# A relational graph layer: PE fetches a fourth tile of the second half in three of four turns, and the loops go over four turns

## The chip, the cores and the metric

The kernel runs on one core of a Trainium2 chip. The metric is the device time of one execution in microseconds; the median of several executions is compared. Engines are named as in the profile: PE multiplies matrices (PEld is its loading of weights), DVE and ACT work on vectors, POOL issues gathers here, SP issues plain transfers.

## What is computed

A graph layer with 16 relations, then a residual and a layer norm, over 3125 nodes of 64 features and 103,125 edges sorted by their target `dst`:

```python
h = feat[src]
def step(m, rw):
    r, w_r = rw
    mask = jnp.where(etypes == r, 1.0, 0.0).astype(h.dtype)
    return m + mask[:, None] * (h @ w_r), None
m, _ = jax.lax.scan(step, m0, (jnp.arange(n_rels), weight))
out = jax.ops.segment_sum(m, dst, num_segments=feat.shape[0])
x = _layernorm(x + out, axis=-1)
```

## The kernel before

The edges are cut into tiles of 128, 13 tiles to a group, 62 groups. A **turn** i (0 to 30) takes two groups, u = 0 and u = 1. For each group the kernel needs the feature rows of its 13 x 128 sources (`rows`), multiplies them by one-hot matrices of target and relation (`onehot`, made by DVE) into `agg` in PSUM (`aggregate`, L785), and once per turn multiplies `agg` by the weights into `rel` (`relate`, L810), which DVE adds to the output. Features are carried as three bfloat16 parts, so that a product with a one-hot matrix is exact.

The rows come in two ways. POOL gathers most tiles from memory by an indirect DMA each (`fetch`, L323). The first tiles of a group PE fetches itself (`fetch_own`, L755): for each of 25 blocks of 125 nodes it multiplies a selection matrix (`pick`, 0 or 1 where an edge's source is that node) by the block's features `xp`, 25 products a tile, into `own`; ACT copies `own` to `rows` (`take_pair`, L433). The picks of 20 blocks come from DVE (L531), those of 5 from ACT in two passes (`act_picks`, L408); both compare a narrowed copy of the source indices (`src_h`, L384), which SP had spread over the partitions.

How many tiles PE fetches stands in `own_count` (L207): four of u = 0 in every turn; of u = 1 four in odd turns and three (`FEWER`) in even ones, where POOL's extra gather (L334) brings the fourth. `cut_width` (L220) makes the picks of u = 1 as wide as they are needed, 3 x 172 = 516 for four tiles or 384 for three. In turn 0 PE fetches nothing of u = 1.

Every engine has its own program and waits for the others by semaphores; there is no scheduler, the order is that of the code. PE's turn i is: `fetch_own(i, 1)`, `relate(i - 1)`, `aggregate(i, 0)`, a transpose of `rel`, `fetch_own(i + 1, 0)`, `aggregate(i, 1)`. So a turn has a first half, from the products of u = 1, and a second, from those of u = 0 for the turn after. POOL gathers for (i, u) once `aggregate(i - 1, u)` has left `rows` free and ACT has written the indices. The picks for (i + 1, 1) are made in the second half of turn i.

`group_loop` (L196) writes out turns 0 and 1, then loops on the engine itself (`Fori`) over pairs of turns, fourteen rounds for turns 2 to 29, and writes out turn 30. The argument `odd` tells the two turns of a round apart.

Of the kernel before, what the change touches and what calls it, by code (L numbers as in the profile page):

```python
# [5 lines left out]
def gnn_resnorm(nc, x, src, dst, etype, weight, out):  # L6
# [18 lines left out]
    P = 128  # L25
    GT = 13
    OWN = (4, 4)
    FEWER = 3
    LATE = GT - 3
# [46 lines left out]
    with ctx:  # L76
# [119 lines left out]
        def group_loop(eng, body, first=0, last=LAST + 1):  # L196

            assert LAST % 2 == 0
            for i in range(first, 2):
                body(i, i % 2 == 1)  # L200
            with eng.Fori(1, LAST // 2) as k:
                body(k * 2, False)
                body(k * 2 + 1, True)
            if last > LAST:
                body(LAST, False)

        def own_count(u, odd):  # L207

            return OWN[u] if u == 0 or odd else FEWER

# [9 lines left out]
        def cut_width(u, odd):  # L220

            return CUTW[u] if own_count(u, odd) == OWN[u] else FEWER * P // CUT

# [26 lines left out]
        def _(sp):  # L250
# [31 lines left out]
            def turn(i, odd):  # L282
                spread_sources(i, 0)
                spread_sources(i, 1)
# [18 lines left out]
        def _(pool):  # L303
# [19 lines left out]
            def fetch(i, u, odd):  # L323
# [9 lines left out]
                if own_count(u, odd) == FEWER:  # L333
# [8 lines left out]
            def turn(i, odd):  # L342
                fetch(i, 0, odd)
                fetch(i, 1, odd)
# [12 lines left out]
        def _(act):  # L357
# [26 lines left out]
            def narrow_sources(i, u, odd):  # L384
# [4 lines left out]
                w = cut_width(u, odd)  # L389
                act.activation(src_h[u][:, :, 0:w], src_b[u][0:NP, 0:CUT * w].rearrange("p (c w) -> p c w", c=CUT), ACT.Copy, bias=-float(MID)).then_inc(src_h_ready[u], 1)  # L390
# [17 lines left out]
            def act_picks(i, u, part, odd):  # L408
# [12 lines left out]
                if part < 2:  # L421
                    for b in range(b0, b1):
                        last = act.activation(away[:, b, 0:CUT * cut_width(u, odd)].rearrange("p (c w) -> p c w", c=CUT), src_h[u][:, :, 0:cut_width(u, odd)], ACT.Abs,  # L423
                                              bias=node_neg[:, VPICK + b:VPICK + b + 1])
                    last.then_inc(away_ready, 1)
                else:
                    act.wait_ge(away_ready, part - 1 if is_first(i) else i * 4 + (2 * u + part - 3))
                    for b in range(b0, b1):
                        last = act.activation(pick[u][:, VPICK + b, 0:CUT * cut_width(u, odd)], away[:, b, 0:CUT * cut_width(u, odd)], ACT.Relu, bias=one[:, :], scale=-1.0)  # L429
# [3 lines left out]
            def take_pair(i, u, k, odd):  # L433
# [3 lines left out]
                n = min(2, own_count(u, odd) - 2 * k)  # L437
# [11 lines left out]
            narrow_sources(0, 0, False)  # L449
            act.wait_ge(const_set, 5)  # L450
            act_picks(0, 0, 0, False)
            act_picks(0, 0, 1, False)
            group_indices(0, 1)
            act_picks(0, 0, 2, False)
            act_picks(0, 0, 3, False)
# [4 lines left out]
            narrow_sources(1, 0, True)  # L460
            act_picks(1, 0, 0, True)
            take_pair(0, 0, 0, False)
            act_picks(1, 0, 1, True)
            take_pair(0, 0, 1, False)
# [7 lines left out]
            def turn(i, odd, more=True):  # L472
                if more and not is_first(i):
                    narrow_sources(i + 1, 0, not odd)
                if not is_first(i):
                    take_agg(i - 1, 1)
                if more and not is_first(i):
                    act_picks(i + 1, 0, 0, not odd)
                if has_own(i, 1):
                    take_pair(i, 1, 0, odd)  # L480
                if more and not is_first(i):
                    act_picks(i + 1, 0, 1, not odd)
                if has_own(i, 1):
                    take_pair(i, 1, 1, odd)
                if more:
                    act_picks(i + 1, 0, 2, not odd)
                if not is_first(i):
                    take_rel(i - 1)
                if more:
                    act_picks(i + 1, 0, 3, not odd)  # L490
                    group_indices(i + 1, 0)
                if more:
                    narrow_sources(i + 1, 1, not odd)
                take_agg(i, 0)
                if more:
                    act_picks(i + 1, 1, 0, not odd)
                    take_pair(i + 1, 0, 0, not odd)
                    act_picks(i + 1, 1, 1, not odd)
                    act_picks(i + 1, 1, 2, not odd)
                    take_pair(i + 1, 0, 1, not odd)  # L500
                    act_picks(i + 1, 1, 3, not odd)
                    group_indices(i + 1, 1)
            group_loop(act, turn, last=LAST)
            turn(LAST, False, more=False)
# [24 lines left out]
        def _(dve):  # L529
            v = nc.vector  # L530
            def picks(i, u, odd):  # L531
# [4 lines left out]
                for b in range(VPICK):  # L536
                    v.tensor_scalar(pick[u][:, b, 0:CUT * cut_width(u, odd)], src_h[u][:, :, 0:cut_width(u, odd)], node[:, b:b + 1], None, ALU.is_equal).then_inc(pick_ready[u], 1)  # L537
# [26 lines left out]
            picks(0, 0, False)  # L564
# [31 lines left out]
            picks(1, 0, True)  # L596
# [54 lines left out]
            def turn(i, odd, more=True):  # L651
                if is_first(i):
                    pass
                elif more:
                    picks(i + 1, 0, not odd)
# [8 lines left out]
                if more:  # L664
                    picks(i + 1, 1, not odd)
# [7 lines left out]
            turn(LAST, False, more=False)  # L673
# [70 lines left out]
        def _(pe):  # L744
# [10 lines left out]
            def fetch_own(i, u, odd):  # L755
# [12 lines left out]
                for h in range(own_count(u, odd)):  # L768
# [8 lines left out]
                    if h == 1 or h == own_count(u, odd) - 1:  # L777
# [7 lines left out]
            def aggregate(i, u, odd, at):  # L785
# [41 lines left out]
            fetch_own(0, 0, False)  # L827
# [17 lines left out]
            def turn(i, odd, more=True):  # L845
                if has_own(i, 1):
                    fetch_own(i, 1, odd)
                if is_first(i):
                    pe.wait_ge(par_in, 16)
                    aggregate(i, 0, odd, window_starts(i, 0))  # L850
                    fetch_own(i + 1, 0, not odd)
                    aggregate(i, 1, odd, window_starts(i, 1))
# [3 lines left out]
                aggregate(i, 0, odd, window_starts(i, 0))  # L856
                turn_rel(i - 1)
                if more:
                    fetch_own(i + 1, 0, not odd)
                else:  # L860
                    transpose_x(0, 3)
                aggregate(i, 1, odd, window_starts(i, 1))
# [5 lines left out]
            turn(LAST, False, more=False)  # L868
# [62 lines left out]
```

## Time and profile before

| | |
|---|---|
| median of 3 executions | 1331.49 us (1329.45 to 1337.53) |
| the profiled execution | 1334.55 us, span 1332.7 us |
| mean granted clock of PE | 0.785 |
| busy share of the span | PE 68%, weight loads 60%, DVE 49%, ACT 47%, POOL 41% |
| DMA | 58.93 MB, 44 GB/s over the span |

The span goes from the first to the last instruction of the core. Busy shares are means over the run; which engine is waited for has to be read turn by turn. In the rows below a line's first numbers are start and length in microseconds, L766 and the like are lines of the kernel, "own<-xp,pick" names output and inputs, and the bracket gives the idle time ahead of it and what ended that; "issue" is a wait that the profile cannot put down to anything.

### The profile page before, as it was taken

The numbers are of one execution on the slowest core, as the hardware profiler recorded it, in microseconds if no ns is written. First come the engines' busy times: TensorE is split into PE (matmuls) and PEld (weight loads), VectorE is DVE, ScalarE is ACT, GpSimd is POOL, SyncE is SP. The second block draws the span as 40 slices with busy tenths as digits, with TensorE's granted clock in tenths as the row PEclk, the third lists the DMA queues.
The fourth block names the chain that finished last, engine by engine and source line by source line (L and its number), as shares of the span: only waits on it lengthen the run. The fifth ranks groups of instructions, "written<-read, shape, count | busy, mean of one in ns | idle before, by whom it ended". The sixth has DMA issues, their size and how long they took to land.

```text
span 1332.7 us, 25286 instructions
## 1 busy us (share of the span) xinstructions
PE 907.0 (68%) x8746; PEld 800.5 (60%) x8747; DVE 656.4 (49%) x2201; ACT 628.6 (47%) x1217; POOL 552.5 (41%) x591
## 2 busy tenths in 40 slices
PE   4586675766767667676676757676676767667676
PEld 3475565755657557565665646665575756556575
DVE  6744635446355363544635355354544455353544
ACT  5554453644535445354453535444463535545442
POOL 4634534345344343433435344343534344353441
PEclk9687877878878687786877877677877788686886
DMA  6211211111111111111112111111111111111111
GB/s 160 59 41 40 51 32 49 38 41 49 38 43 41 37 47 39 43 41 37 47 32 51 34 45 43 34 45 34 51 39 39 39 39 45 34 49 38 35 28 35
DMA packets 29901, 58.93 MB, mean 44 GB/s; under 512 B 11656, under 2 KB 11906, under 8 KB 29882
## 3 DMA queue, kind: packets, MB, share of 16 engines
q0 software_dynamic: 18464, 37.85, 11.0%
q1 hardware_dynamic: 11110, 20.02, 5.5%
q10 hardware_dynamic: 308, 0.80, 0.3%
q8 instruction: 12, 0.20, 0.1%
q14 instruction: 7, 0.06, 0.0%
HBM read 56.23 MB, written 2.40 MB: 44 GB/s over the span
## 4 chain that ended last, share of the span: by engine, by line
PE 66%; issue 29%; DVE 2%; ACT 1%; DMA 1%; ACTq 0%; DVEq 0%
PE own L766 49%; PE agg L804 11%; PE rel L817 6%; DVE pick L537 1%; DMA x_sb<-in_x 1%; ACT pick L429 1%; PE own L914 0%; PE rel L824 0%; DVE outT L646 0%; PE own L842 0%; DVE onehot L604 0%; DVE x_sb L680 0%; ACT rows L439 0%; ACT idx L375 0%; DVE sqsum L736 0%
## 5 line engine op out<-in xcount | busy, mean ns | idle before, releaser
L766 PE MATMUL own<-xp,pick 125*128 125x192 bf16 x5725 | 655.7, 272 | 379.6 <-issue 367.9
L766 PEld LDWEIGHTS own<-xp,pick 125*128 125x128 bf16 x5725 | 545.4, 108 | 478.1 <-issue 461.6
L338 POOL DMA_INDIRECT rows<-x_parts,gidx x558 | 528.9, 948 | 612.1 <-ACT gidx L382 246.1
L537 DVE TENSOR_SCALAR pick<-src_h,node 125x516 bf16<-125x516 f16 (+1 forms) x1220 | 459.4, 456 | 292.0 <-ACT src_h L390 289.6
L438 ACT ACTIVATE rows<-own 128x384 bf16<-128x384 f32 x122 | 57.4, 470 | 644.0 <-remote 568.6
L621 DVE TENSOR_TENSOR outT<-outT,rel 64x32 f32 x124 | 22.3, 180 | 358.3 <-PE rel L824 345.9
L423 ACT ACTIVATE away<-src_h,node_neg 125x516 bf16<-125x516 f16 (+1 forms) x305 | 192.4, 693 | 12.0 <-PE own L766 10.4
L429 ACT ACTIVATE pick<-away,one 125x516 bf16<-125x516 bf16 (+1 forms) x305 | 192.0, 696 | 0.0
L804 PE MATMUL agg<-onehot,rows 128*128 128x112 bf16 x2418 | 168.4, 243 | 18.7 <-DVE onehot L604 10.6
L804 PEld LDWEIGHTS agg<-onehot,rows 128*128 128x128 bf16 x2418 | 164.4, 118 | 20.9 <-issue 20.5
L604 DVE TENSOR_SCALAR onehot<-ramp,krel 128x112 bf16<-128x112 bf16 x806 | 148.8, 261 | 5.4 <-PE agg L804 5.4
L817 PE MATMUL rel<-w_pair,aggT 128*128 128x64 f32 x496 | 86.5, 343 | 9.2 <-issue 9.1
L817 PEld LDWEIGHTS rel<-w_pair,aggT 128*128 128x128 f32 x496 | 84.1, 261 | 13.8 <-issue 13.7
L402 ACT ACTIVATE aggT<-agg 64x512 f32<-64x512 f32 x124 | 73.0, 589 | 20.8 <-PE agg L804 12.3
L334 POOL DMA_INDIRECT rows<-x_parts,gidx x16 | 15.1, 942 | 136.1 <-PE agg L804 74.6
L394 ACT ACTIVATE agg<-zeros 128x1024 f32<-128x1024 bf16 x64 | 65.8, 1028 | 2.0
L390 ACT ACTIVATE src_h<-src_b 125x516 f16<-125x516 int32 (+1 forms) x61 | 36.6, 600 | 0.0
L439 ACT ACTIVATE rows<-own 128x128 bf16<-128x128 f32 x122 | 32.4, 266 | 0.0
L382 ACT ACTIVATE gidx<-idx 128x13 int32 (+1 forms) x62 | 13.0, 209 | 0.0
L824 PE MATMUL rel<-ident,rel_rows 128*64 128x128 f32 x31 | 9.5, 307 | 0.4 <-ACT rel_rows L446 0.4
L446 ACT ACTIVATE rel_rows<-rel 128x64 f32<-128x64 f32 x31 | 7.0, 226 | 5.8 <-PE rel L817 4.4
L747 PE MATMUL own<-ident,src_f 62*128 62x62 f32 x13 | 1.6, 313 | 9.3 <-DVE src_f L550 9.3
(67 smaller groups left out, 84.8 us busy)
## 6 DMA issues: line engine op xcount, KB each, us to landing
src_b<-in_src SPq DMA_DIRECT2D x61, 258.0 KB
rows<-x_parts,gidx POOLq DMA_INDIRECT x577
x_parts<-xp SPq DMA_DIRECT2D x1, 728.0 KB
x_parts<-xp SPq DMA_DIRECT2D x1, 672.0 KB
out<-x_sb SPq DMA_DIRECT2D x2, 224.0 KB
x_sb<-in_x ACTq DMA_DIRECT2D x1, 364.0 KB
x_sb<-in_x ACTq DMA_DIRECT2D x1, 336.0 KB
src_i<-in_src SPq DMA_DIRECT2D x1, 312.0 KB
```

What stands on the lines that cost most here:

```text
L338: pool.indirect_dma_start(rows[:, u, j, :], None, x_parts, bass.IndirectOffsetOnAxis(ap=gidx[:, u, j:j + 1], axis=0)).then_inc(rows_in[u] ...
L390: act.activation(src_h[u][:, :, 0:w], src_b[u][0:NP, 0:CUT * w].rearrange("p (c w) -> p c w", c=CUT), ACT.Copy, bias=-float(MID)).then_inc ...
L394: act.activation(agg[u][:, :, :], zeros[:, :].rearrange("p (h k) -> p h k", h=2), ACT.Copy).then_inc(agg_copied[u], 1)
L402: act.activation(aggT[q * D:(q + 1) * D, :, u, :], agg[u][q * D:(q + 1) * D, :, :].rearrange("d h (n r two) -> d r (h n) two", r=RQ, two=2 ...
L423: last = act.activation(away[:, b, 0:CUT * cut_width(u, odd)].rearrange("p (c w) -> p c w", c=CUT), src_h[u][:, :, 0:cut_width(u, odd)], A ...
L429: last = act.activation(pick[u][:, VPICK + b, 0:CUT * cut_width(u, odd)], away[:, b, 0:CUT * cut_width(u, odd)], ACT.Relu, bias=one[:, :], ...
L438: act.activation(rows[:, u, 2 * k:2 * k + n, 0:SPLIT * D], pair[:, 0:n, 0:SPLIT * D], ACT.Copy).then_inc(own_rows[u], 1)
L537: v.tensor_scalar(pick[u][:, b, 0:CUT * cut_width(u, odd)], src_h[u][:, :, 0:cut_width(u, odd)], node[:, b:b + 1], None, ALU.is_equal).the ...
L604: last = v.tensor_scalar(onehot[:, u, j, :], ramp[:, :, 0:R], krel[:, bass.ds(i * (2 * GT) + (u * GT + j), 1)], None, ALU.is_equal)
L766: return nc.tensor.matmul(own_slot(u, h), pick[u][:, b, h * P:(h + 1) * P], xp[:, b, 0:SPLIT, :].rearrange("p s d -> p (s d)"), start=(b = ...
L804: last = nc.tensor.matmul(agg[u][:, int(j >= HALF[1]), bass.ds(at[j], KEYS)], rows[:, u, j, s * D:(s + 2) * D], onehot[:, u, j, :], start= ...
L817: last = nc.tensor.matmul(rel[:, 0:D], aggT[:, q, :, :].rearrange("d u n -> d (u n)"), w_pair[:, q, :], start=(q == 0), stop=(q == RQ - 1))
```

## The change

`odd` becomes `kind`, the turn's number modulo four (`CYCLE`). `own_count` gives three tiles of u = 1 where the kind is 0 and four elsewhere, so turns 2, 6, 10, 14, 18, 22, 26 and 30 go from three to four; turns 4, 8, ..., 28 keep three. The loops go over four turns instead of two, seven rounds for turns 2 to 29. All else in the diff hands `kind` down in place of `odd`.

```diff
+    CYCLE = 4
...
         def group_loop(eng, body, first=0, last=LAST + 1):
 
-            assert LAST % 2 == 0
+            assert LAST % CYCLE == 2
             for i in range(first, 2):
-                body(i, i % 2 == 1)
-            with eng.Fori(1, LAST // 2) as k:
-                body(k * 2, False)
-                body(k * 2 + 1, True)
+                body(i, i)
+            with eng.Fori(0, LAST // CYCLE) as k:
+                for n in range(2, CYCLE + 2):
+                    body(k * CYCLE + n, n % CYCLE)
             if last > LAST:
-                body(LAST, False)
-
-        def own_count(u, odd):
-
-            return OWN[u] if u == 0 or odd else FEWER
+                body(LAST, LAST % CYCLE)
+
+        def own_count(u, kind):
+
+            return FEWER if u == 1 and kind == 0 else OWN[u]
+
+        def next_kind(kind):
+            return (kind + 1) % CYCLE
...
-                    if j == FEWER and own_count(u, odd) == FEWER:
-                        pe.wait_ge(fourth_in, (i // 2 + 1) * 16 if isinstance(i, int) else (i + 2) * 8)
+                    if j == FEWER and own_count(u, kind) == FEWER:
+                        pe.wait_ge(fourth_in, (i // CYCLE + 1) * 16 if isinstance(i, int) else i * (16 // CYCLE) + 16)
```

On PE the loop's body begins with turn 2. Before, its first products are two tiles and one (25 products a tile); ISA rows set registers.

```order
L201 UNCONDITIONAL_BRANCH
L201 ISA
L762 ISA
L766 MATMUL own<-xp,pick 128x192 x50
L770 ISA
L766 MATMUL own<-xp,pick 128x192 x25
L813 ISA
L817 MATMUL rel<-w_pair,aggT 128x64 x8
```

After, at the same place:

```order
L202 UNCONDITIONAL_BRANCH
L202 ISA
L766 ISA
L770 MATMUL own<-xp,pick 128x192 x50
L774 ISA
L770 MATMUL own<-xp,pick 128x192 x50
L817 ISA
L821 MATMUL rel<-w_pair,aggT 128x64 x8
```

The second row of products has 50 instead of 25, and the rest stands as it stood.

On POOL the loop's body before, two turns; each DMA is one gather, L334 the extra one of u = 1.

```order
L201 UNCONDITIONAL_BRANCH
L201 ISA
L326 REGISTER_ALU
L338 DMA rows<-x_parts,gidx 128x256 x9
L334 DMA rows<-x_parts,gidx 128x256
L338 DMA rows<-x_parts,gidx 128x256 x9
L326 REGISTER_ALU
L338 DMA rows<-x_parts,gidx 128x256 x18
L201 REGISTER_ALU
L201 COMPARE_AND_BRANCH
```

And after, four turns; L338 is now the extra gather and L342 the others.

```order
L330 REGISTER_ALU
L342 DMA rows<-x_parts,gidx 128x256 x18
L330 REGISTER_ALU
L342 DMA rows<-x_parts,gidx 128x256 x18
L330 REGISTER_ALU
L342 DMA rows<-x_parts,gidx 128x256 x9
L338 DMA rows<-x_parts,gidx 128x256
L342 DMA rows<-x_parts,gidx 128x256 x9
L330 REGISTER_ALU
L342 DMA rows<-x_parts,gidx 128x256 x18
L202 REGISTER_ALU
L202 COMPARE_AND_BRANCH
```

The extra gather has moved from the first turn of a pair to the third of four, and the body is twice as long, on POOL as on every other engine.

## Rows read from the trace of the kernel before

**Rows 1.** The page, parts 1, 3 and 4: engines, a DMA queue, the last chain.

```profile
PE 907.0 (68%) x8746; PEld 800.5 (60%) x8747; DVE 656.4 (49%) x2201; ACT 628.6 (47%) x1217; POOL 552.5 (41%) x591
...
q8 instruction: 12, 0.20, 0.1%
...
PE 66%; issue 29%; DVE 2%; ACT 1%; DMA 1%; ACTq 0%; DVEq 0%
```

**Rows 2.** Timeline of PE, first half of turn 14: start, length, line, operation, count.

```profile
613.57 5.70 PE L766 MATMUL own<-xp,pick 125*128 125x192 bf16 x67
...
628.48 3.66 PE L817 MATMUL rel<-w_pair,aggT 128*128 128x64 f32 x16 [0.40 <-issue]
631.94 3.85 PE L804 MATMUL agg<-onehot,rows 128*128 128x112 bf16 x39
```

**Rows 3.** Timeline of PE, first half of turn 15.

```profile
656.20 5.52 PE L766 MATMUL own<-xp,pick 125*128 125x192 bf16 x65 [0.71 <-issue]
...
669.69 4.33 PE L766 MATMUL own<-xp,pick 125*128 125x192 bf16 x28 [0.40 <-issue]
673.86 1.92 PE L817 MATMUL rel<-w_pair,aggT 128*128 128x64 f32 x16
```

**Rows 4.** Timeline of POOL, turn 14: its first and last gather.

```profile
614.35 0.94 POOL L334 DMA_INDIRECT rows<-x_parts,gidx  x1 [9.70 <-PE agg L804]
...
625.59 0.94 POOL L338 DMA_INDIRECT rows<-x_parts,gidx  x1 [0.30 <-issue]
```

**Rows 5.** Windows of the half-turns: length, busy by engine, clock, DMA; sums of 14.

```profile
282.39:300.37 17.98, 12.44 (x132) 11.06 (x132) 10.19 (x33) 10.25 (x21) 9.44 (x10) 0.84 0.19 51
...
sum 302.68, PE 203.37 PEld 182.72 DVE 141.74 ACT 144.84 POOL 132.07; mean PE 14.53 PEld 13.05 DVE 10.12 ACT 10.35 POOL 9.43
...
sum 307.84, PE 219.67 PEld 195.62 DVE 142.65 ACT 146.38 POOL 118.91; mean PE 15.69 PEld 13.97 DVE 10.19 ACT 10.46 POOL 8.49
...
sum 285.42, PE 194.55 PEld 170.50 DVE 152.14 ACT 138.95 POOL 118.92; mean PE 13.90 PEld 12.18 DVE 10.87 ACT 9.92 POOL 8.49
...
sum 282.04, PE 194.60 PEld 170.28 DVE 137.51 ACT 129.17 POOL 118.88; mean PE 13.90 PEld 12.16 DVE 9.82 ACT 9.23 POOL 8.49
```

**Rows 6.** Groups by shape, the picks on DVE: total and mean ns.

```profile
L537 DVE TENSOR_SCALAR pick<-src_h,node 125x516 bf16<-125x516 f16 x920 | 362.0, 473 | 292.0 <-ACT src_h L390 289.6 <-PE own L766 2.5
...
L537 DVE TENSOR_SCALAR pick<-src_h,node 125x384 bf16<-125x384 f16 x300 | 97.4, 403 | 0.0
```

**Rows 7.** Waits of DVE, whole run: total us, times, longest.

```profile
DVE pick L537 <- ACT src_h L390: 289.6, 30, 11.7
```

**Rows 8.** Timeline of ACT, end of turn 14.

```profile
654.15 1.95 ACT L429 ACTIVATE pick<-away,one 125x516 bf16<-125x516 bf16 x3
```

**Rows 9.** Timeline of PE, turn 30.

```profile
1291.24 6.35 PE L766 MATMUL own<-xp,pick 125*128 125x192 bf16 x75 [0.38 <-issue]
...
1306.16 3.54 PE L804 MATMUL agg<-onehot,rows 128*128 128x112 bf16 x36 [0.45 <-issue]
```

**Rows 10.** DMA queues: packets, MB, share of 16 engines, in three stretches.

```profile
q8 instruction: 6, 0.10, 0.3%
...
q0 software_dynamic: 15264, 31.29, 11.2%
q1 hardware_dynamic: 7200, 13.21, 4.2%
...
q8 instruction: 1, 0.02, 6.2%
```

**Rows 11.** Windows: the stretch of those six packets, and the loop's first round.

```profile
57.33:177.34 120.01, 84.16 (x844) 74.43 (x843) 58.41 (x201) 57.75 (x114) 49.86 (x54) 0.81 0.16 42
113.26:197.41 84.15, 57.26 (x565) 50.43 (x566) 40.71 (x140) 39.81 (x79) 34.92 (x37) 0.80 0.16 42
```

**Rows 12.** PE's branches at the loop's end and at L247: ns, first to last.

```profile
L201 PEldq COMPARE_BRANCH  x14: 76/208/252, 196.4 to 1289.9; - x14
...
L247 PEldq COMPARE_BRANCH  x1: 337/337/337, 1318.6 to 1318.6; - x1
```

More of the change, by code:

```diff
@@ L280, in _, with turn @@
                     sp.dma_start(pv[p0:p1, b0:b1, :], xp[p0:p1, b0:b1, :, :].rearrange("p b s d -> p b (s d)")).then_inc(parts_out, 16)
-            def turn(i, odd):
+            def turn(i, kind):
                 spread_sources(i, 0)
@@ L321, in _, with fetch @@
             pool.wait_ge(parts_out, 64)
-            def fetch(i, u, odd):
+            def fetch(i, u, kind):
                 if not is_first(i):
@@ L340, in fetch, with turn @@
                         bass.IndirectOffsetOnAxis(ap=gidx[:, u, j:j + 1], axis=0)).then_inc(rows_in[u] if j < LATE else late_in[u], 16)
-            def turn(i, odd):
-                fetch(i, 0, odd)
-                fetch(i, 1, odd)
+            def turn(i, kind):
+                fetch(i, 0, kind)
+                fetch(i, 1, kind)
             group_loop(pool, turn)
@@ L406, in take_agg, with act_picks @@
                 clear_agg(u)
-            def act_picks(i, u, part, odd):
+            def act_picks(i, u, part, kind):
                 if part == 0:
@@ L422, in act_picks @@
                     for b in range(b0, b1):
-                        last = act.activation(away[:, b, 0:CUT * cut_width(u, odd)].rearrange("p (c w) -> p c w", c=CUT), src_h[u][:, :, 0:cut_width(u, odd)], ACT.Abs,
+                        last = act.activation(away[:, b, 0:CUT * cut_width(u, kind)].rearrange("p (c w) -> p c w", c=CUT), src_h[u][:, :, 0:cut_width(u, kind)], ACT.Abs,
                                               bias=node_neg[:, VPICK + b:VPICK + b + 1])
@@ L470, in _, with turn @@
             clear_agg(1)
-            def turn(i, odd, more=True):
+            def turn(i, kind, more=True):
                 if more and not is_first(i):
-                    narrow_sources(i + 1, 0, not odd)
+                    narrow_sources(i + 1, 0, next_kind(kind))
                 if not is_first(i):
@@ L530, in _, with picks @@
             v = nc.vector
-            def picks(i, u, odd):
+            def picks(i, u, kind):
                 dve.wait_ge(src_h_ready[u], own_turns(i, u) + 1)
@@ L649, in _, with turn @@
             dve.wait_ge(out_zeroed, 1)
-            def turn(i, odd, more=True):
+            def turn(i, kind, more=True):
                 if is_first(i):
@@ L654, in turn @@
                 elif more:
-                    picks(i + 1, 0, not odd)
+                    picks(i + 1, 0, next_kind(kind))
                 else:
@@ L664, in turn @@
                 if more:
-                    picks(i + 1, 1, not odd)
+                    picks(i + 1, 1, next_kind(kind))
                     onehots(i + 1, 0)
@@ L753, in _, with fetch_own @@
             edge_transposes(src_f, own[0:2], srcT_done)
-            def fetch_own(i, u, odd):
+            def fetch_own(i, u, kind):
                 if not is_first(i):
@@ L767, in product @@
                                             xp[:, b, 0:SPLIT, :].rearrange("p s d -> p (s d)"), start=(b == 0), stop=(b == NB - 1))
-                for h in range(own_count(u, odd)):
+                for h in range(own_count(u, kind)):
                     if u == 1 and h == 2:
@@ L843, in transpose_x, with turn @@
                     last.then_inc(xT_done, 1)
-            def turn(i, odd, more=True):
+            def turn(i, kind, more=True):
                 if has_own(i, 1):
-                    fetch_own(i, 1, odd)
+                    fetch_own(i, 1, kind)
                 if is_first(i):
                     pe.wait_ge(par_in, 16)
-                    aggregate(i, 0, odd, window_starts(i, 0))
-                    fetch_own(i + 1, 0, not odd)
-                    aggregate(i, 1, odd, window_starts(i, 1))
+                    aggregate(i, 0, kind, window_starts(i, 0))
+                    fetch_own(i + 1, 0, next_kind(kind))
+                    aggregate(i, 1, kind, window_starts(i, 1))
                     pe.wait_ge(w_centered, 2)
@@ L867, in _ @@
             group_loop(pe, turn, last=LAST)
-            turn(LAST, False, more=False)
+            turn(LAST, LAST % CYCLE, more=False)
             with go_general(pe):
```

84 lines of the change are left out of this document (42 added, 42 removed).

## The prediction, made before the changed kernel ran

> **What bounds the kernel now.** I read the page first: PE is busy 68% of the span, the chain that ends last runs 66% on PE and 29% on "issue", and no other engine has more than 2% of it [rows 1]. So the question is what a turn costs PE, and a turn falls into two halves: the first begins with the products of u = 1 (`fetch_own(i, 1)`), the second with those of u = 0 for the next turn.
>
> The timeline of two neighbouring first halves shows the shape of it. Turn 14 fetches three tiles by PE (75 products): 67 products run in 5.70 us, or 0.085 us each, then the other eight take until 628 [rows 2]. Turn 15 fetches four (100 products): 65 fast ones in 5.52 us, a slow stretch until 669.69, then the last 28 in 4.33 us [rows 3]. The slow stretch belongs to POOL's gathers: in turn 14 the first of ten is issued at 614.35, the last at 625.59 and done at 626.53, a pitch of 1.25 us [rows 4], and PE is free again at 628.48, 1.95 us later. In turn 15, with nine gathers, PE is free 13.5 us after it began; in turn 14 after 14.9 us. What holds PE there no row says; for the sum it is enough that the stretch ends with the gathers and that one gather less ends it about 1.25 us sooner.
>
> After the slow stretch of turn 14 PE goes on slowly: 3.66 us for the 16 matmuls of `rel` and 3.85 us for the 39 of `agg` [rows 2]. In turn 15 the 28 leftover products come first, and `rel` then takes 1.92 us [rows 3].
>
> **The change, part by part.** Turns 2, 6, ..., 26 (seven, in the loop) and turn 30 (after it) go from three tiles to four; the turns divisible by four keep three. Per changed turn PE gets 25 more products, POOL one gather less, and the picks for u = 1 become 516 wide instead of 384.
>
> *A changed turn in the loop.* The kernel before holds fourteen turns of each kind, so the cost is read from it and not built up. First halves with three tiles: 302.68 us for 14, mean 21.62; with four: 307.84, mean 21.99 [rows 5]. The added products at 0.085 us (2.1 us) are thus nearly paid by the shorter slow stretch and the faster `rel` and `agg`: +0.37. The wider picks lie in the second half before. On DVE they cost 20 x (473 - 403) = 1.4 us [rows 6], covered by the 289.6 us in 30 waits, 9.7 us each on average, in which DVE waits for `src_h` [rows 7]; without that cover they would cost 1.4 us a turn. On ACT they are not quite covered: its last three picks run from 654.15 to 656.10, and PE's next products start at 656.20 [rows 3, 8]. Second halves ahead of a four-tile turn take 285.42 / 14 = 20.39 us, ahead of a three-tile turn 282.04 / 14 = 20.15 [rows 5]: +0.24. Together +0.61, for seven turns **+4.3 us**. Bounds: without the one odd three-tile half of 17.98 us [rows 5] the mean of the other thirteen is 21.90, which leaves +0.33 a turn or +2.3; +1.0 a turn, or +7, is as far as the scatter of such halves allows. Two changed turns now follow each other's kind (four tiles, then picks for four); that pairing does not stand in the trace, but the ACT work of the two halves is parted by the waits for the slow stretch, so I add nothing.
>
> *Turn 30.* Here the kernel before had luck: 75 products ran from 1291.24 in 6.35 us, all before the slow stretch, and `agg` was done at 1306.16 + 3.54 = 1309.70 [rows 9], 18.46 us after the start. With four tiles it is one gather shorter (-1.25) and 25 products longer (+2.1 at the fast pace), +0.9 at least; at the mean of four-tile halves it would be +3.5. I take **+2.7**, with the 0.24 for its picks in it.
>
> *The loop's body.* All loops go over four turns instead of two, so their code doubles. PE's instructions are fetched in blocks: between 57.33 and 177.33 us six packets on the instruction queue q8 [rows 10] stand against 844 matmuls and 843 weight loads [rows 11], some 240 to 280 instructions a block, as a seventh packet may lie on the edge. A round of the loop before is 565 matmuls and 566 loads [rows 11], 4.0 to 4.7 blocks; the new one is twice that and 50 more, some 2,310, or 8.3 to 9.6 blocks, without the register instructions. From 197 to 1280 us no packet goes over q8, only q0 and q1 move [rows 10]: the body of two turns stays where it is. Whether one of four turns stays too, no row can show. If it doesn't, each of six jumps back (seven rounds, the last falls through) waits for a block, and blocks are fetched again all through the round.
>
> What a jump then costs: PE's only long jump forward in the trace is at 1318.6 us, and a q8 packet runs from 1319.66 on, 6.2% of 16 engines for 1.42 us, so 1.41 us long [rows 10, 12]: the block lies there 2.4 us after the jump. At the end of a round before, the branch is recorded at 196.4 us [rows 12] and the next products start at 197.41 [rows 11], 1.0 us later. So the start would slip by 1.4 us, or by 2.2 if the 0.8 us from branch to product comes on top: I take 1.8. It is lost in full: gathers and slow stretch are where they were, and some 20 products that no longer fit ahead of it run behind it. 6 x 1.8 = **+10.8 us**. Lower bound 0 (code stays, or the jump is hidden); upper bound 4 us a jump (a second block behind the first), +24. The blocks fetched in line cost nothing: the first round before, which still fetched its code, took 84.15 us [rows 11], and the mean round is (302.68 + 307.84 + 285.42 + 282.04) / 14 = 84.14 [rows 5].
>
> The Trainium skill, "Runtime: NRT & Kernel Launch", section "Instruction fetch mechanics", says that PE's instruction memory is 128 KiB or 2,048 instructions, refilled in blocks of 16 KiB, and that a taken branch to a block that is not held waits for its fetch. By that the new body would not be held, and the sum is the one with the +10.8. The same section says that only two blocks are held at a time; by that the kernel before would fetch in every round too and the change would add nothing here, which the empty q8 between 197 and 1280 us speaks against.
>
> DVE's, ACT's and POOL's bodies double as well. DVE's jump lies ahead of the long waits for `src_h` [rows 7], so a late block there is hidden; ACT's lies ahead of `src_h` itself and is in the upper bound.
>
> **The sum.** +4.3 + 2.7 + 10.8 = +17.8 us. The profiled execution took 1334.55 us, 3.06 above the median of the three runs, 1331.49. 1334.55 + 17.8 = 1352.4, on the median's scale **1349 us**, 1.3% slower.
>
> **The rivals.** *The doubled code stays held.* For it: nothing in the trace shows a limit. Against it: PE's twelve blocks [rows 1] come one by one as they are reached, six of them in those 120 us, and not all at the start. Then +7.0: 1338 us, within 1%.
>
> *The slow stretch comes late in the changed halves, and they get faster.* In the half of 17.98 us [rows 5], and in turn 30 [rows 9], PE got through all its products before the slow stretch. If a changed half ran so, it would take 17.98 + 2.1 - 1.25 = 18.8 us instead of 21.62; with the 0.24 that is -2.5 a turn, -20 for eight: 1311 us. The point from which it decides: PE must start over 100 products before the stretch begins, where turn 15 got to 65. Against it: the four-tile halves average 21.99, so it does not go that way in them.
>
> *Every fetched block stalls PE.* Nine blocks in seven rounds, 63 times half of the 1.41 us: +44 more, about 1393 us. Against it is the first round's 84.15 us.
>
> That the change does not do what it says is ruled out by the order of the instructions above: 50 and 50 products where 50 and 25 stood.
>
> **How the numbers follow.** Forecast (code fetched anew, a slip per jump): 0.63. Code held: 0.27. Faster halves: 0.05. Stalls at every block: 0.05. The predicted time is the forecast's, 1349. The lower end takes in the held code with the small terms, 1331.5 + 2.3 + 0.9 = 1335, and a little below; the upper end the large ones, 1331.5 + 7 + 3.7 + 24 = 1366. About 1%, 13 us, is what a measurement of this kernel can tell from no change. Slower by over 1% means over 1344.8: three quarters of the forecast's share and all of the stalls, 0.53; faster 0.05; the rest, 0.42, within 1%.
>
> **What would show it.** In the profile after: some 60 to 70 packets on q8 in all and a steady trickle between 200 and 1280 us if the code is fetched anew, 17 or so in the first 300 us and at the end if it is held; the start of the first products after each branch about 2.8 us behind the branch instead of 1.0; 5,925 products in all and eight gathers fewer; first halves near 22.0 us and second ones near 20.4 in the changed turns; the last turn's `agg` 2 to 3 us later. The forecast is wrong if q8 stays empty in the loop, if the jump costs nothing though q8 is busy, or if two four-tile turns in a row run differently from single ones.

## The result, and the profile after

| | before | after |
|---|---|---|
| median | 1331.53 us | 1340.20 us |
| the profiled execution, its span | 1334.55, 1332.7 us | 1337.7, 1335.9 us |

The ratio is 1.0062, with a 95% interval of 1.0043 to 1.0080: the change costs about 8.2 us, 0.6%. The forecast, 1349 us, was 17.5 us above the median before. The direction came out as forecast, the size did not: less than half.

Line numbers have moved by four: L770 are PE's own products, L821 `rel`, L808 `agg`, L342 the gathers, L202 the loop. The page first: PE, the queue that brings its instructions, and the last chain, which answer to [rows 1].

```profile
PE 910.3 (68%) x8946; PEld 801.3 (60%) x8947; DVE 667.1 (50%) x2201; ACT 639.0 (48%) x1217; POOL 545.7 (41%) x583
...
q8 instruction: 83, 1.36, 0.4%
...
PE 63%; issue 30%; ACT 4%; DVE 2%; another core or an unknown queue 1%; DMA 1%; ACTq 0%; DVEq 0%
```

PE has its 200 products more and POOL its eight gathers fewer, as the change says. q8 has 83 packets where it had 12. The DMA queues between 197 and 1280 us (packets, MB, share of 16 engines) show where they lie; there [rows 10] had only q0 and q1.

```profile
q0 software_dynamic: 15104, 30.96, 11.2%
q1 hardware_dynamic: 7200, 13.21, 4.0%
q8 instruction: 70, 1.15, 0.4%
q14 instruction: 33, 0.27, 0.1%
```

Seventy packets of q8 run inside the loop: PE's body of four turns is not kept from round to round, that of two was. (q14 carries code of other engines; their branches at the loop's end last 40 to 72 ns in both kernels, so none of them waits in the branch as PE does.) PE's branches at the loop's end (ns least, median, most; first and last start) answer to [rows 12]:

```profile
L202 PEldq COMPARE_BRANCH  x7: 83/3383/3710, 279.2 to 1290.0; - x7
```

Six of the seven jump back and last 3.3 to 3.7 us, where the longest lasted 0.25; the seventh falls through in 0.083. What PE does behind the first of them stands in its timeline from the end of turn 5 on, and answers to [rows 3] (four tiles, no jump):

```profile
278.73 1.54 PE L808 MATMUL agg<-onehot,rows 128*128 128x112 bf16 x22
282.94 6.09 PE L770 MATMUL own<-xp,pick 125*128 125x192 bf16 x53 [2.67 <-issue]
...
293.77 4.97 PE L770 MATMUL own<-xp,pick 125*128 125x192 bf16 x43 [0.39 <-issue]
298.58 1.92 PE L821 MATMUL rel<-w_pair,aggT 128*128 128x64 f32 x16
300.35 2.08 PE L808 MATMUL agg<-onehot,rows 128*128 128x112 bf16 x39
```

The branch begins at 279.2 and the products at 282.94, 3.7 us later instead of 1.0: the slip is 2.7 us. But look at the other end of the slow stretch. It is over at 293.77, 10.8 us after PE's start, and not 13.5 as in [rows 3]. POOL's timeline, its first and last gather of this half and the first of the next, tells why:

```profile
281.04 0.94 POOL L342 DMA_INDIRECT rows<-x_parts,gidx  x1 [9.20 <-PE agg L808]
...
291.04 0.94 POOL L342 DMA_INDIRECT rows<-x_parts,gidx  x1 [0.30 <-issue]
303.47 0.94 POOL L342 DMA_INDIRECT rows<-x_parts,gidx  x1 [11.49 <-ACT gidx L386]
```

The gathers began 1.9 us *ahead* of PE's late start (in turn 14 of before it is 0.8 us behind it [rows 2, 4]). They wait for the `agg` that stands ahead of the jump, and not for anything behind it. The last one is done at 291.98, and the stretch ends 1.8 us later, as it did in turn 14 of before (1.95): it ends by the gathers, and not by PE's start. Ahead of it PE got through 53 products instead of 65, and behind it 43 ran instead of 28: fifteen more, yet 4.97 us instead of 4.33. The whole half takes 19.9 us instead of 21.8.

The windows from the start of a second half to the end of the first half behind it sum this up (length, busy by engine). After, the six pairs with a jump in the middle (turns 5 and 6, ..., 25 and 26), and the seven pairs where a jump used to be and now is none (turns 3 and 4, ..., 27 and 28):

```profile
sum 255.19, PE 179.26 PEld 160.41 DVE 126.71 ACT 124.80 POOL 101.92; mean PE 29.88 PEld 26.74 DVE 21.12 ACT 20.80 POOL 16.99
...
sum 290.01, PE 193.41 PEld 170.81 DVE 137.58 ACT 135.99 POOL 125.54; mean PE 27.63 PEld 24.40 DVE 19.65 ACT 19.43 POOL 17.93
```

And before, the thirteen pairs around its jumps, then the fourteen pairs that go into a four-tile half without one:

```profile
sum 543.63, PE 370.60 PEld 328.73 DVE 255.54 ACT 254.48 POOL 233.03; mean PE 28.51 PEld 25.29 DVE 19.66 ACT 19.58 POOL 17.93
...
sum 593.26, PE 414.22 PEld 366.12 DVE 294.79 ACT 285.33 POOL 237.83; mean PE 29.59 PEld 26.15 DVE 21.06 ACT 20.38 POOL 16.99
```

A pair with a jump and four tiles takes 255.19 / 6 = 42.5 us, where such a pair without a jump took 593.26 / 14 = 42.4. Two more profiles of the changed kernel (its repeats below) give 43.2 and 43.3. That is 0.1 to 0.9 us more than before's pairs; against the four-tile pairs without a jump in the same three profiles (42.3, 42.0 and 42.0 us) it is 0.3 to 1.3 us. So of its slip of 2.7 a jump nets 1.3 us at most. Split in two, the six pairs above show where it goes: the second halves with the jump take 138.79 / 6 = 23.1 us, 2.5 to 2.9 more than the others ahead of four tiles (20.2 and 20.7), and the first halves behind them 19.4 instead of 21.8, 2.4 less.

A pair that lost its jump takes 290.01 / 7 = 41.4 us instead of 543.63 / 13 = 41.8. That 0.4 us is no more than a hint: before's thirteen range from 38.8 to 43.3 us, and the profiled execution of before lies 3.0 us above its median, that of after 2.5 below its own.

Last, turn 30, which answers to [rows 9]:

```profile
1290.88 6.10 PE L770 MATMUL own<-xp,pick 125*128 125x192 bf16 x72
...
1303.75 2.47 PE L770 MATMUL own<-xp,pick 125*128 125x192 bf16 x13 [0.40 <-issue]
1306.01 3.57 PE L821 MATMUL rel<-w_pair,aggT 128*128 128x64 f32 x16
1309.37 3.85 PE L808 MATMUL agg<-onehot,rows 128*128 128x112 bf16 x39
```

`agg` ends at 1313.22, 22.3 us after the start instead of 18.5: +3.9. Twenty-eight of the hundred products did not get through ahead of the slow stretch, and `rel` and `agg` ran at their slow pace.

### The profile page after: what moved, and what is told of

It reads as the page before. It is cut to its first block, busy times and chain, and to the rows that moved or that the text cites. A ratio compares the mean times of both kernels' runs of the same rounds, so it can differ in the third digit from the quotient of the medians.

```text
span 1335.9 us, 25517 instructions
## 1 busy us (share of the span) xinstructions
PE 910.3 (68%) x8946; PEld 801.3 (60%) x8947; DVE 667.1 (50%) x2201; ACT 639.0 (48%) x1217; POOL 545.7 (41%) x583
## 4 chain that ended last, share of the span: by engine, by line
PE 63%; issue 30%; ACT 4%; DVE 2%; another core or an unknown queue 1%; DMA 1%; ACTq 0%; DVEq 0%
PE own L770 50%; PE agg L808 8%; PE rel L821 4%; ACT pick L433 2%; DMA x_sb<-in_x 1%; DVE pick L541 1%; DVE outT L650 0%; ACT away L427 0%; PE own L918 0%; ACT rows L443 0%; PE rel L828 0%; DVE x_sb L684 0%; ACT rows L442 0%; DVE outT L625 0%
## 5 line engine op out<-in xcount | busy, mean ns | idle before, releaser
L770 PE MATMUL own<-xp,pick 125*128 125x192 bf16 x5925 | 688.8, 275 | 395.4 <-issue 384.0
L770 PEld LDWEIGHTS own<-xp,pick 125*128 125x128 bf16 x5925 | 575.2, 109 | 498.8 <-issue 481.3
L342 POOL DMA_INDIRECT rows<-x_parts,gidx x558 | 528.9, 948 | 690.0 <-ACT gidx L386 417.2
L541 DVE TENSOR_SCALAR pick<-src_h,node 125x516 bf16<-125x516 f16 (+1 forms) x1220 | 470.4, 465 | 290.2 <-ACT src_h L394 287.3
L427 ACT ACTIVATE away<-src_h,node_neg 125x516 bf16<-125x516 f16 (+1 forms) x305 | 196.8, 708 | 12.4 <-PE own L770 10.8
L625 DVE TENSOR_TENSOR outT<-outT,rel 64x32 f32 x124 | 22.3, 180 | 353.5 <-PE rel L828 341.1
L433 ACT ACTIVATE pick<-away,one 125x516 bf16<-125x516 bf16 (+1 forms) x305 | 196.3, 710 | 0.0
L808 PE MATMUL agg<-onehot,rows 128*128 128x112 bf16 x2418 | 148.1, 228 | 9.3 <-issue 9.3
L808 PEld LDWEIGHTS agg<-onehot,rows 128*128 128x128 bf16 x2418 | 145.3, 108 | 9.8 <-issue 9.4
L821 PEld LDWEIGHTS rel<-w_pair,aggT 128*128 128x128 f32 x496 | 73.5, 234 | 7.1 <-issue 7.0
L821 PE MATMUL rel<-w_pair,aggT 128*128 128x64 f32 x496 | 75.0, 315 | 3.2 <-issue 3.2
L338 POOL DMA_INDIRECT rows<-x_parts,gidx x8 | 7.5, 942 | 63.4 <-ACT gidx L386 63.1
```

The costliest lines, as they stand in the source:

```text
L342: pool.indirect_dma_start(rows[:, u, j, :], None, x_parts, bass.IndirectOffsetOnAxis(ap=gidx[:, u, j:j + 1], axis=0)).then_inc(rows_in[u] ...
L427: last = act.activation(away[:, b, 0:CUT * cut_width(u, kind)].rearrange("p (c w) -> p c w", c=CUT), src_h[u][:, :, 0:cut_width(u, kind)], ...
L541: v.tensor_scalar(pick[u][:, b, 0:CUT * cut_width(u, kind)], src_h[u][:, :, 0:cut_width(u, kind)], node[:, b:b + 1], None, ALU.is_equal).t ...
L770: return nc.tensor.matmul(own_slot(u, h), pick[u][:, b, h * P:(h + 1) * P], xp[:, b, 0:SPLIT, :].rearrange("p s d -> p (s d)"), start=(b = ...
L808: last = nc.tensor.matmul(agg[u][:, int(j >= HALF[1]), bass.ds(at[j], KEYS)], rows[:, u, j, s * D:(s + 2) * D], onehot[:, u, j, :], start= ...
L821: last = nc.tensor.matmul(rel[:, 0:D], aggT[:, q, :, :].rearrange("d u n -> d (u n)"), w_pair[:, q, :], start=(q == 0), stop=(q == RQ - 1))
```

## The experiments

The theory after this: the code is fetched anew, but a late start of PE is mostly given back, because the half behind it is timed by the gathers. The rivals: the jump costs its slip in full and something else became faster; or the added products are what costs, and the code nothing.

**The loops over four turns alone.** The tile counts of before in the loops of after:

```diff
-            return FEWER if u == 1 and kind == 0 else OWN[u]
+            return FEWER if u == 1 and kind % 2 == 0 else OWN[u]
```

> Loops over four turns as in the change, but PE fetches three and four tiles of u = 1 in turn, as before: the code's share of the change alone. Theory (the jump back costs PE some 2.7 us, and the slow stretch behind it, which ends with the gathers and not with PE, gives most of that back): about 1 us a jump, +6 us or a ratio of 1.0045. Rival 1 (code costs nothing in the end, the added products are the cost): 0 us. Rival 2 (the jump costs in full, and the products bring something back): 6 x 2.7, +16 us.

Measured: 1364.36 against 1362.27 us, ratio 1.0015 (0.9999 to 1.0032), +2.1 us, below the theory's +6 and nearest to the first rival. (This and the next three kernels ran on another chip, where the kernel before takes 1362 us.) The longer loops cost next to nothing net, where +10.8 had been forecast for them.

**After with every turn written out, no loop.**

```diff
-            with eng.Fori(0, LAST // CYCLE) as k:
-                for n in range(2, CYCLE + 2):
-                    body(k * CYCLE + n, n % CYCLE)
...
+            for i in range(first, min(last, LAST + 1)):
+                body(i, i % CYCLE)
```

> The change's counts (four tiles in three of four turns) with every turn written out, so that no engine jumps back: the products' share alone. Theory: +3 us (turn 30 and little else). Rival 1: +8 us, the whole of the change. Rival 2: -8 us. If blocks fetched in line cost something, all three grow alike, and the flat kernel with the counts of before shows by how much.

Measured: 1334.57 us, 0.9791 (0.9760 to 0.9821), 28 us faster than the kernel before, which none of the three had expected.

**The same with the tile counts of before.**

> The counts of before with every turn written out: neither jumps nor added products, but all code fetched in line. Theory and both rivals: 0 us within 3. A cost of a fetched block of its own would show here: with some 70 blocks, 0.3 us each would be +20 us.

Measured: 1314.98 us, 0.9643 (0.9612 to 0.9674), faster than both kernels, by 47 us where 0 within 3 had been expected. Its PE fetches code all along, 62 packets on q8 between 197 and 1280 us, and no cost of that shows. Written out, the eight changed turns cost 1334.57 - 1314.98 = 19.6 us, almost three times the 7.0 forecast for them in loops. Windows of the first halves of turns 3, 7, ..., 27, which follow a changed turn, show where (length, busy by engine, granted clock, DMA share, GB/s). With the changed turns, the first, the third and the sum:

```profile
163.74:184.80 21.06, 15.05 (x156) 13.29 (x157) 10.24 (x34) 10.40 (x22) 8.52 (x9) 0.84 0.16 42
...
491.90:515.73 23.83, 17.85 (x160) 16.35 (x158) 10.19 (x33) 10.84 (x21) 8.52 (x9) 0.71 0.14 37
...
sum 160.31, PE 119.54 PEld 107.97 DVE 71.41 ACT 74.47 POOL 59.58; mean PE 17.08 PEld 15.42 DVE 10.20 ACT 10.64 POOL 8.51
```

With the counts of before, the sum:

```profile
sum 149.35, PE 106.15 PEld 94.39 DVE 71.66 ACT 72.77 POOL 59.56; mean PE 15.16 PEld 13.48 DVE 10.24 ACT 10.40 POOL 8.51
```

Turn 11 with the changed turns, PE's timeline behind the slow stretch:

```profile
505.70 3.68 PE L765 MATMUL own<-xp,pick 125*128 125x192 bf16 x22 [1.77 <-issue]
509.17 3.57 PE L816 MATMUL rel<-w_pair,aggT 128*128 128x64 f32 x16
512.53 3.26 PE L803 MATMUL agg<-onehot,rows 128*128 128x112 bf16 x39
```

Eleven of the 19.6 us lie in these seven halves, though nothing was added in them. Five of the seven run at a granted clock of 0.71 instead of 0.84, and PE is busy for 17.9 us with the same work instead of 15.1; `rel` takes 3.57 us as in turn 14 of before [rows 2], not 1.92. A four-tile turn behind a four-tile turn can run differently from one behind a three-tile turn, which the prediction had named as a sign against it; in after's loops it does not show: the same halves take 21.8 us there on average, as [rows 5] lets expect.

**Four tiles in every turn, in loops of two turns.** The fourth gather of u = 1 stays for turn 0 alone:

```diff
-            return OWN[u] if u == 0 or odd else FEWER
+            return OWN[u]
```

> Four tiles of u = 1 in every turn but turn 0, loops over two turns as before: fifteen changed turns instead of eight, code hardly longer. Theory (a changed turn costs +0.3 to +0.6 us, turn 30 +3): +8 us, 1.006. Rival 1 (the products carry the whole +8.7 of the change, about 1 us each): +15 us. Rival 2 (products bring 1 us each): -12 us.

Measured: 1379.24 us, 1.0124 (1.0099 to 1.0150), +17.0 us for fifteen changed turns, 1.1 us each: the first rival's size and not the theory's +8. So the added products cost, and without any change of the loops; each a little over the bound of 1.0 that the prediction gave a turn.

**The changed kernel once more, and with turn 30 back at three tiles.** The picks of turn 30 stay as wide as for four.

> The changed kernel itself once more, beside the others of this group and, if the chip is the same, beside the four runs so far, whose kernel before takes 1362 us and not 1331. Theory now (the added products carry the time, about 1 us a changed turn, and the jumps a net 0 to 4 us): +8 to +12 us, 1.006 to 1.009. Rival (the jumps cost in full on some chips): +16 us or more.

Measured: 1336.26 against 1329.14 us, 1.0051 (1.0032 to 1.0071).

```diff
-            return FEWER if u == 1 and kind == 0 else OWN[u]
+            return FEWER if u == 1 and kind in (0, CYCLE) else OWN[u]
...
-            turn(LAST, LAST % CYCLE, more=False)
+            turn(LAST, CYCLE, more=False)
```

> The changed kernel with turn 30 back at three tiles (its picks stay 516 wide); the seven changed turns of the loop and the four-turn loops stay. Theory: turn 30 is worth 3 to 4 us of the change, so 3 to 4 us less than the changed kernel, +5 us or 1.004 against the kernel before. Rival (turn 30 costs what any changed turn costs): 1 us less.

Measured: 1334.53 us, 1.0033 (1.0011 to 1.0055). Turn 30 is worth 0.0018 of 1329, 2.4 us; the intervals overlap, so this is a size and no proof.

**The jump at another place.** Six jumps that cost little may be cheap, or may be expensive and given back. PE's loop is rotated by half a turn, so that the jump stands ahead of `aggregate(i, 1)`, behind which comes no stretch that ends with gathers already under way: these gathers wait for that very `agg`.

```diff
+            turn(0, 0)
+            turn(1, 1)
+            front(2, 2)
+            with pe.Fori(0, LAST // CYCLE - 1) as k:
+                for n in range(2, CYCLE + 2):
+                    back(k * CYCLE + n, n % CYCLE)
+                    front(k * CYCLE + (n + 1), (n + 1) % CYCLE)
```

Here `back(i)` is `aggregate(i, 1)`, and `front(i)` the rest of a turn up to it; the last four turns are written out, which leaves five jumps.

> The changed kernel with PE's loop turned by half a turn: PE's jump back, five times instead of six, stands behind the products of u = 0 and ahead of the last aggregate of a turn, where no slow stretch follows that could give the lost time back; all other engines as in the change. Theory (at its old place the slow stretch gives the loss back): 5 x 2.5 us lost in full in place of a net 0 to 4, so about 10 us above the changed kernel, +18 us or 1.013 against the kernel before. Rival (a jump costs PE little anywhere): level with the changed kernel, 1.006.

Measured: 1349.46 us, 1.0153 (1.0114 to 1.0191), +20 us, or 13.5 above the changed kernel on the same chip (0.0102 of 1329). The branch, the first `agg` behind it and the sum of the five second halves in which a jump lies:

```profile
L883 PEldq COMPARE_BRANCH  x6: 83/3469/3747, 320.2 to 1176.3; - x6
```

```profile
319.34 3.24 PE L770 MATMUL own<-xp,pick 125*128 125x192 bf16 x23 [0.26 <-issue]
325.74 3.44 PE L808 MATMUL agg<-onehot,rows 128*128 128x112 bf16 x39 [3.16 <-issue]
```

```profile
sum 118.37, PE 74.22 PEld 64.73 DVE 68.16 ACT 53.11 POOL 42.55; mean PE 14.84 PEld 12.95 DVE 13.63 ACT 10.62 POOL 8.51
```

The branch is as long as in the changed kernel, PE waits 3.16 us in front of `agg`, and a half with the jump takes 118.37 / 5 = 23.7 us where the same half of the last round, which falls through, takes 20.2 and those of the changed kernel's turns 2, 6, ..., 26 take 20.7. So a jump costs 3.0 to 3.5 us there, five of them 15 to 17.5. Not all of that is the jump itself. At this place PE's program loads the window starts of `agg` into registers, and behind the jump this load runs while PE stands still:

```profile
L785 PEldq TENSOR_LOAD <-par_row x1: 1111/1111/1111, 324.2 to 324.2; - x1
```

In the last round the same load runs at 1176.5, beside the products. Five such loads are 5.6 of the 13.5 us; some 8 us are left above the changed kernel, with one jump fewer. Little is given back behind these jumps: the first halves that follow take 21.2 us on average where those of the changed kernel (turns 3, 7, ..., 27) take 21.8. So what made the jump cheap at its old place was the place.

**Fewer gathers.** If the slow stretch is the gathers', it must end earlier with fewer of them.

```diff
-                for j in range(OWN[u], GT):
+                for j in range(OWN[u] if isinstance(i, int) else OWN[u] + 4, GT):
```

> The kernel before with four gathers less in every half of turns 2 to 29 (tiles 4 to 7 are left out, so those rows are stale and the result is wrong there): POOL issues five or six instead of nine or ten. Theory (PE's slow stretch ends with the gathers): it ends some 5 us sooner in each of 56 halves; PE's products and ACT's picks behind it then bound the half at some 17 us instead of 21, so 150 to 250 us less. Rival (the slow stretch is PE's own, or belongs to the picks): the slow stretch stays, and the time with it.

Measured: 992.66 against 1329.14 us, 0.7465 (0.7430 to 0.7501): 337 us less for 224 gathers, 1.5 us each, and more than the 250 expected at most. PE and POOL, second half of turn 2:

```profile
122.90 5.78 PE L766 MATMUL own<-xp,pick 125*128 125x192 bf16 x68
129.44 0.32 PE L766 MATMUL own<-xp,pick 125*128 125x192 bf16 x2 [0.77 <-issue]
130.88 2.64 PE L766 MATMUL own<-xp,pick 125*128 125x192 bf16 x30 [1.11 <-issue]
```

```profile
128.79 0.95 POOL L338 DMA_INDIRECT rows<-x_parts,gidx  x1 [0.31 <-issue]
```

The last of five gathers is issued at 128.79 and done at 129.74; PE is free at 130.88, 8.0 us after its start, where nine gathers held it for 13.5. The stretch starts as before, after 68 products, and ends with the gathers. The half behind the jump has the same stretch and the same gathers.

**The changed kernel and the four-turn loops alone, on one chip.** Both were repeated beside each other, on the chip of the two that follow.

> The changed kernel on the same chip as the three below, so that the share of the code can be taken from one group. Theory: +7 to +9 us against the kernel before, 1.005 to 1.007.

> Four-turn loops with the counts of before once more (first measured at 1.0015 on another chip). Theory: the jumps' net cost is 0 to 3 us, so 1.000 to 1.002, and the added products carry the rest of the changed kernel's time, 5 to 7 us. Rival: code and products share evenly, 1.003.

Measured: 1340.32 us, 1.0092 (1.0055 to 1.0128), and 1330.71 us, 1.0017 (0.9993 to 1.0040), +2.2 us, against 1328.47. The loops alone again add hardly anything, though they fetch as much code as the changed kernel. Of the four-turn loops with the counts of before, PE's instruction queue between 197 and 1280 us, and the branch:

```profile
q8 instruction: 71, 1.16, 0.4%
```

```profile
L202 PEldq COMPARE_BRANCH  x7: 83/3423/3790, 281.8 to 1293.8; - x7
```

The difference of the two, 0.0075 of 1328 or 10 us, is what the added products cost here, give or take 6 by the two intervals; the main comparison less the first of these loops, on another chip, gives 8.2 - 2.1 = 6.

**Who gains from being written out.** The counts of before; PE written out and the others in loops of two turns:

```diff
+            flat = eng.engine == PE_ENG
...
+            if flat:
+                for i in range(2, LAST):
+                    body(i, i % 2)
```

> The counts of before; PE's turns written out, all other engines with two-turn loops as before. The kernel with every engine written out took 0.964. Theory: the gain is PE's, whose instructions then come without registers in their waits and addresses, so it is kept: 0.965 to 0.975. Rival: the gain is another engine's, 0.995 to 1.005.

Measured: 1322.20 us, 0.9948 (0.9917 to 0.9978). The thirteen pairs around PE's former jumps:

```profile
sum 538.33, PE 366.35 PEld 325.34 DVE 255.71 ACT 253.69 POOL 233.04; mean PE 28.18 PEld 25.03 DVE 19.67 ACT 19.51 POOL 17.93
```

538.33 against 543.63 us: 0.4 us a pair, the same as the pairs showed where the changed kernel lost a jump. But the fourteen other pairs, in which there was no jump to lose, got shorter too, 0.3 us each against the 593.26 of before:

```profile
sum 588.89, PE 405.31 PEld 357.91 DVE 294.63 ACT 284.68 POOL 237.66; mean PE 28.95 PEld 25.57 DVE 21.05 ACT 20.33 POOL 16.98
```

So the 6.3 us that the medians gain can't be put down to the thirteen jumps, and that a jump to code that is held costs PE anything is not shown.

Then the reverse, with `flat` for all engines but PE:

> The counts of before; PE with its two-turn loop as before, all other engines written out. Theory (the gain of the written-out kernel is PE's): 0.995 to 1.005. Rival: 0.965 to 0.975, the gain lies with the others, above all POOL, whose gathers set the slow stretch.

Measured: 1297.22 us, 0.9772 (0.9746 to 0.9798), the fastest of the kernels that do all the work. The theory here was that the gain of writing out is PE's; it fell. On this chip 31 us come from the other engines and 6 from PE. PE's waits before its own products and before `rel`, in that kernel and in the kernel before (total us, times, longest):

```profile
PE own L775 <- issue: 303.9, 419, 1.9
PE rel L826 <- issue: 44.1, 53, 1.9
```

```profile
PE own L766 <- issue: 367.9, 435, 1.9
...
PE rel L817 <- issue: 9.1, 15, 1.1
```

PE waits 64 us less at its products and 35 us more at `rel`: 29 us less together, and not near a loop's end alone. These are that kernel's thirteen pairs around PE's jumps, then its fourteen others:

```profile
sum 523.61, PE 361.51 PEld 323.80 DVE 255.01 ACT 253.95 POOL 233.62; mean PE 27.81 PEld 24.91 DVE 19.62 ACT 19.53 POOL 17.97
...
sum 575.27, PE 413.06 PEld 360.84 DVE 294.83 ACT 286.29 POOL 238.36; mean PE 29.50 PEld 25.77 DVE 21.06 ACT 20.45 POOL 17.03
```

Against the 543.63 and 593.26 of before the first lost 1.5 us a pair and the second 1.3. Which engine's program does it, and by what, was not tried.

## Why the prediction was wrong in size

**What held.** The body of two turns stays and that of four does not: 83 packets on q8, 70 of them in the loop, where 60 to 70 in all were forecast. The Trainium skill, "Runtime: NRT & Kernel Launch", section "Instruction fetch mechanics", gives PE's memory as 2,048 instructions and says that a taken branch to a block that is not held waits; the traces agree, with branches of 3.3 to 3.7 us for the body of some 2,310 instructions and of 0.25 at most for that of some 1,130. The line in the same section of the Trainium skill that the memory is only two blocks, 32 KiB over 16 KiB, does not agree for PE with the empty q8 of before. Blocks fetched in line show no cost: the kernels that write PE out fetch 61 and 62 packets in the same stretch and are faster. The rivals of the held code and of a stall at every block are out. The first of them gave 1338 us, closer than the forecast; as the code was not held, that is luck.

**What failed: "It is lost in full".** The prediction put a slip of 1.8 us on each of six jumps, let all of it stay, and got +10.8. The slip itself is larger, 2.7 us, since the branch takes 3.3 to 3.7 us and not the 2.4 that the packet behind the jump at L247 suggested [rows 10, 12]. But the loops alone measure +2.1 and +2.2 us (upper ends 4.4 and 5.3), where the term was +10.8. That the jump costs almost nothing though q8 is busy was one of the prediction's own signs of being wrong.

What was missed is that PE's late start makes the half behind it shorter. The prediction said itself that gathers and slow stretch stay where they were, and then charged the slip on top. The products that no longer fit ahead of the stretch do run behind it, but fifteen more of them took 0.64 us more there; the half behind a jump takes 19.4 us instead of 21.8. Put where the gathers wait for what comes behind it, the jump keeps most of its price, and with four gathers fewer the stretch ends 5.5 us earlier.

How the rest of the sum closes is not shown. By the profiles of the changed kernel six jumps net 2 to 8 us over pairs without one. By the profile of the four-turn loops alone, an execution 7.5 us above its kernel's median, it is 1.8 us a jump (43.4 us against 41.6 for its pairs without one), 11 for six. The loops measure +2. The thirteen jumps to held code that are gone may give something back, for which the sum had no term. But the 0.4 us a pair that speaks for it is as large as what pairs without a jump gained when PE was written out.

**The added products: near the forecast in sum.** Forecast +4.3 in the loop and +2.7 in turn 30, 7.0 together. Measured: 6 by the main comparison less the loops, 10 (give or take 6) by the two kernels on one chip; turn 30 alone 2.4 by its experiment and 3.9 in the profile, against 2.7. In loops of two turns a changed turn costs 17.0 / 15 = 1.13 us instead of the 0.61 taken, which would make the term in the loop 7.9. The wider picks stayed hidden on DVE and nearly so on ACT, as the waits said: in the profile of the changed kernel second halves ahead of a four-tile turn took 20.2 and 20.7 us on average where no jump followed (turns 4, 8, ..., 28 and 2, 6, ..., 26), ahead of a three-tile turn 20.0; 20.4 and 20.15 had been taken.

**The slip at the sum.** +7.0 for the products and +2 for the loops are +9, against +8.2 measured; the forecast's +17.8 differs by the one term of the jumps.

**What stays open.** Why the slow stretch holds PE at all: that it ends with the gathers is shown, what passes between them is not. Why programs written out for the other engines make PE's waits 29 us shorter, and which engine does it. What a jump to held code costs. And why one chip takes 1362 us for the kernel before, which takes 1328 to 1332 in the other three comparisons.

## What to carry to other kernels

A late start costs what the next thing that ends on its own time does not give back: before adding a stall in full, ask what times the stretch behind it, and whether that thing waits for the stalled engine. Where a longer loop body has to be fetched anew, the place of its jump decides: here it netted 0.3 to 1.8 us ahead of work that gathers pace, and cost 3.0 to 3.5 us, with a register load of 1.1 us in it, where they wait for it. Where code runs through in line, writing the turns out made this kernel 2.3% faster with PE still in a loop, and 3.6% faster, on another chip, with every engine written out.

## What was not expected of the hardware

PE's granted clock goes with the slow `rel` and `agg` of some halves. These windows of the kernel before show it around the slow stretch of turn 15 (length, busy by engine, granted clock, DMA share, GB/s):

```profile
656.20:661.72 5.52, 5.52 (x65) 5.37 (x66) 4.86 (x13) 3.96 (x6) 3.77 (x4) 1.00 0.31 84
661.72:669.69 7.97, 1.70 (x8) 0.69 (x7) 5.33 (x21) 0.00 (x0) 4.72 (x5) 0.81 0.19 49
669.69:671.50 1.81, 1.81 (x12) 1.67 (x12) 0.00 (x0) 1.69 (x4) 0.00 (x0) 0.50 0.00 0
671.50:674.00 2.50, 2.50 (x20) 2.33 (x19) 0.00 (x0) 0.81 (x2) 0.00 (x0) 0.59 0.00 0
674.00:678.00 4.00, 3.82 (x58) 3.64 (x57) 0.00 (x0) 3.94 (x10) 0.00 (x0) 1.00 0.00 0
```

PE runs at 1.00 (2.4 GHz), does seven or eight products in eight microseconds, comes out of that at 0.50 (1.2 GHz), works without a gap, and is back at 1.00 by 674. Here 28 products were left and bore the low clock, and `rel` takes 1.92 us. With none left in turn 14, whose last eight ran within the stretch [rows 2], and thirteen in turn 30 of the changed kernel, `rel` and `agg` bear it and take 3.6 to 3.9 us each. So a fourth tile costs little in a half where its products fill the time at the low clock. That the count of products left is not all of it is shown by the kernel written out, above: 22 were left in turn 11 and in turn 3, and `rel` took 3.57 us in one and 1.92 in the other.

The clock is also low at the start of the half behind a jump, in which PE had stood still for 2.67 us. The same windows of the changed kernel, turn 6:

```profile
282.94:289.03 6.09, 6.09 (x53) 5.68 (x53) 6.09 (x19) 1.08 (x2) 4.57 (x6) 0.74 0.24 66
...
293.77:295.80 2.03, 2.02 (x13) 1.93 (x14) 0.00 (x0) 1.78 (x5) 0.00 (x0) 0.50 0.00 0
295.80:298.60 2.80, 2.80 (x33) 2.76 (x31) 0.00 (x0) 0.71 (x2) 0.00 (x0) 0.89 0.00 0
```

Here 53 products took 6.09 us at a mean clock of 0.74, where 65 took 5.52 at 1.00. And the price of a gather on PE's path was not expected so high: 1.5 us each, with 1.25 us from one to the next, so that leaving out four of nine or ten shortened a half from about 21 to about 15 us. Part of that goes with the clock: in the second half of turn 2 with fewer gathers it was 1.00 throughout, and PE was busy for 10.7 us instead of the 13.9 of [rows 5].
